# Gather stage of a graph network: passes of four groups, the last dot product ahead of the next rows' wait, the join moved out of the tail

## What was changed

The loop of every engine in the gather stage now holds four groups in its body, with one mixer tile per body. In the first half of the passes a mixer tile is scaled, squared and stored; then the factor's chain runs once; in the second half each tile is loaded again with its tile of x, joined on VectorE and stored. The tail loads the joined tile alone. On VectorE the comparison with the sources is split into its halves, which stand between dot1, dot2 and dot3, and dot3 stands ahead of factor. GpSimd issues one nop for four gathers where it issued four.

```diff
-def ring_steps(eng, finish, *stages):
+def ring_steps(eng, finish, middle, join, *stages):
-    def step(it, end=None):
+    def step(it, hook, u):
         for k in range(TP):
             for f, lag in stages:
                 ...
-            if end:
-                finish(end[0], end[1] + k)
-    def two(j, end):
-        for q in range(2):
-            step(2 * j + q, (j - 1, TP * q) if end else None)
-    step(0)
-    step(1)
-    two(1, True)
-    with eng.Fori(2, NT + 1) as j:
-        two(j, True)
-    finish(NT, 0)
-    with eng.Fori(NT + 1, NS // TP // 2) as j:
-        two(j, False)
-    if NS // TP % 2:
-        step(NS // TP - 1)
+            hook(u, k)
+    step(0, nothing, 0)
+    step(1, nothing, 0)
+    step(2, finish, 0)
+    with eng.Fori(1, NT) as u:
+        step(u + 2, finish, u)
+    step(NT + 2, middle, 0)
+    step(NT + 3, join, 0)
+    with eng.Fori(1, NT) as u:
+        step(u + (NT + 3), join, u)
+    with eng.Fori(2 * NT + 3, NS // TP) as it:
+        step(it, nothing, 0)
...
             # GpSimd, gather
+                pool.nop(nofuse=True)
                 for t in range(TP):
-                    pool.nop(nofuse=True)
                     pool.indirect_dma_start(y[k][:, t], ...
...
             # SyncE, beside the passes
+            def join(u, g):
+                if g == 2 and (not isinstance(u, int) or u):
+                    sp.wait_ge(ft, u + NT)
+                    sp.dma_start(e.mix_d[bass.ds((u - 1) * P, P), :], mix_t).then_inc(ft_st, 16)
+                if g == 3 and (not isinstance(u, int) or u < NT):
+                    sp.wait_ge(ft_st, 16 * u + 16 * NT)
+                    sp.wait_ge(ft_sq, NT)
+                    sp.dma_start(mix_t, e.mix_d[bass.ds(u * P, P), :]).then_inc(ft_ld, 16)
+                    sp.dma_start(x_t, io["x"][bass.ds(u * P, P), :]).then_inc(ft_ld, 16)
...
             # VectorE
+            def middle(_, g):
+                ...   # dl = min(tanh(norm), MAXN) / norm, from the tail
+            def join(u, g):
+                if g == 2:
+                    dve.wait_ge(gam_v, 7)
+                    dve.wait_ge(ft_ld, 32 * u + (16 * NT + 32))
+                    dve.scalar_tensor_tensor(out=mix_t, in0=mix_t, scalar=col(dl, u), in1=x_t, op0=ALU.mult,
                                              op1=ALU.add).then_inc(ft, 1)
-            ring_steps(dve, finish, (dot1, 1), (sources, 0), (dot2, 1), (factor, 0), (dot3, 1), (vectors(0), 0),
+            ring_steps(dve, finish, middle, join, (dot1, 1), (sources(0), 0), (dot2, 1), (sources(1), 0), (dot3, 1), (factor, 0), (vectors(0), 0),
                        (raised(0), 0), (top, 0), (vectors(1), 0), (raised(1), 0))
...
             # ScalarE: finish (the square) at g == 3; middle: sqrt and tanh for the factor
...
             # tail, SyncE
-                sp.dma_start(raw(e, i), io["x"][i * P:(i + 1) * P, :]).then_inc(x_ld[i % NX], 16)
-                sp.dma_start(mixed[:, i % NX], e.mix_d[i * P:(i + 1) * P, :]).then_inc(x_ld[i % NX], 16)
+                sp.dma_start(raw(e, i), e.mix_d[i * P:(i + 1) * P, :]).then_inc(x_ld[i % NX], 16)
             # tail, VectorE
-            def joined(i):
-                dve.wait_ge(x_ld[i % NX], X0 + 32 * (i // NX + 1))
-                dve.scalar_tensor_tensor(out=raw(e, i), in0=mixed[:, i % NX], scalar=col(dl, i), in1=raw(e, i),
-                                         op0=ALU.mult, op1=ALU.add).then_inc(xm, 1)
```

More of the change, by code:

```diff
@@ L139, in ring_steps, with nothing @@
                 f(NS // TP - 1, k - lag + TP)
+def nothing(*_):
+    pass
 def steps(eng, n, step):
@@ L1209, in phase_gather @@
     io = e.io
-    mix_t, bres = ar.take(D), ar.take(D)
+    mix_t, x_t, bres = ar.take(D), ar.take(D), ar.take(D)
     junk = ar.take(D // 2).bitcast(BF16)
-    nf2, o2, gam = (e.stat[:, k] for k in (3, 9, 10))
+    nf2, o2, gam, dl, th = (e.stat[:, k] for k in (3, 9, 10, 6, 7))
     ft_ld, ft, ft_sq, ft_st, gam_v, gam_a = (S(n) for n in (
-        "mix_ld", "mix_scaled", "mix_square", "mix_restored", "gam_vec", "gam_act"))
-    def nothing(*_):
-        pass
+        "mix_ld", "mix_changed", "mix_square", "mix_restored", "gam_vec", "gam_act"))
     def blocks(k):
@@ L1242, in finish @@
             def finish(u, g):
-                if g == 0 and (not isinstance(u, int) or u):
+                if g == 2 and (not isinstance(u, int) or u):
                     sp.wait_ge(ft, u)
                     sp.dma_start(e.mix_d[bass.ds((u - 1) * P, P), :], mix_t).then_inc(ft_st, 16)
-                if g == 1:
+                if g == 3 and (not isinstance(u, int) or u < NT):
                     free(sp, ft_st, 16 * u)
@@ L1249, in finish @@
                     sp.dma_start(mix_t, e.mix_d[bass.ds(u * P, P), :]).then_inc(ft_ld, 16)
-            ring_steps(sp, finish, (load, 0))
-            sp.wait_ge(ft_st, 16 * NT)
+            def middle(_, g):
+                finish(NT, g)
+            def join(u, g):
+                if g == 2 and (not isinstance(u, int) or u):
+                    sp.wait_ge(ft, u + NT)
+                    sp.dma_start(e.mix_d[bass.ds((u - 1) * P, P), :], mix_t).then_inc(ft_st, 16)
+                if g == 3 and (not isinstance(u, int) or u < NT):
+                    sp.wait_ge(ft_st, 16 * u + 16 * NT)
+                    sp.wait_ge(ft_sq, NT)
+                    sp.dma_start(mix_t, e.mix_d[bass.ds(u * P, P), :]).then_inc(ft_ld, 16)
+                    sp.dma_start(x_t, io["x"][bass.ds(u * P, P), :]).then_inc(ft_ld, 16)
+            ring_steps(sp, finish, middle, join, (load, 0))
+            join(NT, 2)
+            sp.wait_ge(ft_st, 2 * NT * 16)
         @block.gpsimd
@@ L1262, in gather @@
                 free(pool, dot_rdy, s + 1 - TP)
+                pool.nop(nofuse=True)
                 for t in range(TP):
-                    pool.nop(nofuse=True)
                     pool.indirect_dma_start(y[k][:, t], None, e.y_d, bass.IndirectOffsetOnAxis(
                         ap=pay[k][:, t, DST:DST + 1].bitcast(U32), axis=0)).then_inc(y_in[k][t], 16)
-            ring_steps(pool, nothing, (gather, 0))
+            ring_steps(pool, nothing, nothing, nothing, (gather, 0))
         @block.vector
@@ L1276, in _, with sources, compare @@
             dve.wait_ge(pl_ld, PLAN * 16 + 16)
[L1278 to L1283, removed]
+            def sources(h):
+                own_t = slice(2 * h, 2 * h + 2)
+                def compare(it, k):
+                    s = TP * it + k
+                    if h == 0:
+                        dve.wait_ge(pay_ld[k], 32 * it + 32)
+                        free(dve, summed, 2 * (s + 1 - TP))
                     dve.scalar_tensor_tensor(out=hot[k][:, own_t],
@@ L1288, in sources @@
                                              op0=ALU.add, op1=ALU.is_equal).then_inc(hot_rdy, 1)
+                return compare
             def factor(it, k):
@@ L1346, in finish, with middle @@
             def finish(u, g):
-                if isinstance(u, int) and u == NT:
-                    return
-                if g == 0:
+                if g == 2:
                     dve.wait_ge(ft_ld, 16 * u + 16)
                     dve.scalar_tensor_tensor(out=mix_t, in0=mix_t, scalar=col(gam, u), in1=bres, op0=ALU.mult,
+                                             op1=ALU.add).then_inc(ft, 1)
+            def middle(_, g):
+                if g == 1:
+                    dve.wait_ge(gam_a, 2)
+                    link(dve.tensor_scalar(nf2, nf2, MIN_NORM, None, ALU.max))
+                    link(dve.reciprocal(dl, nf2))
+                if g == 3:
+                    dve.wait_ge(gam_a, 3)
+                    link(dve.tensor_scalar(th, th, MAXN, None, ALU.min))
+                    link(dve.tensor_tensor(dl, dl, th, ALU.mult))
+            def join(u, g):
+                if g == 2:
+                    dve.wait_ge(gam_v, 7)
+                    dve.wait_ge(ft_ld, 32 * u + (16 * NT + 32))
+                    dve.scalar_tensor_tensor(out=mix_t, in0=mix_t, scalar=col(dl, u), in1=x_t, op0=ALU.mult,
                                              op1=ALU.add).then_inc(ft, 1)
@@ L1400, in finish, with middle @@
                     act.activation(junk, mix_t, ACT.Square, accum_out=col(nf2, u)).then_inc(ft_sq, 1)
+            def middle(_, g):
+                if g == 0:
+                    act.wait_ge(ft_sq, NT)
+                    act.activation(nf2, nf2, ACT.Sqrt).then_inc(gam_a, 1)
+                if g == 2:
+                    act.wait_ge(gam_v, 4)
+                    act.activation(th, nf2, ACT.Tanh).then_inc(gam_a, 1)
             act.activation(o2, o2, ACT.Sqrt).then_inc(gam_a, 1)
-            ring_steps(act, finish, (older, 1), (dot, 0), (newer, 1))
+            ring_steps(act, finish, middle, nothing, (older, 1), (dot, 0), (newer, 1))
             evict(2 * NS - 1)
@@ L1434, in window @@
                     clear(e.ring[:, bass.ds(then, 512)])
-            ring_steps(pe, nothing, (window, 0))
```

(24 more changed lines are left out.)

## The program it belongs to

```python
xn = layernorm(x)
# messages: per edge, the features of the node dst, times edge weights w and edge attributes sh
m0a = wA * es * sh0
m0b = wD * einsum('eud,ed->eu', ev, sh1) * INV_SQRT3     # the dot product of three parts
m1a = wB * es * sh1 ;  m1b = wC * ev * sh0
ns, nv = segment_sum(m, src)                              # sum over the edges of each node
g  = normalised(linear(ns, nv) / sqrt(deg) + self part)
# mixer: its last step maps ft (with a bias) back into the ball: tanh(|ft|) * ft / |ft|, capped
x1 = x + g + mixer(xn)
x  = x1 + experts(layernorm(x1))
```

## Baseline

| | |
|---|---|
| time, median of 3 runs | 4965.39 us (4959.66 to 4965.74) |
| the profiled execution's own time | 4972.04 us |
| its span | 4970.2 us |
| busy: PE / DVE / ACT / POOL | 85% / 76% / 65% / 67% |
| mean granted TensorE clock | 0.964 |
| indirect gathers on GpSimd (L1265) | 1712, mean 975 ns |
| gather stage | about 2160 to 4445 us of the span |

### One profiled run, no edit

The page is one execution under the profiler, slowest core; times in us unless marked ns, Lnnn a source line. Parts: engine busy times, 40 slices in busy tenths (PEclk is TensorE's granted clock), DMA queues, the critical chain, the costliest instruction groups (busy, mean ns, idle before and its releaser), DMA issues. The chain is left out here.

```text
span 4970.2 us, 105953 instructions
## 1 busy us (share of the span) xinstructions
PE 4241.5 (85%) x16332; PEld 2309.7 (46%) x16333; DVE 3783.1 (76%) x9505; ACT 3243.4 (65%) x10357; POOL 3341.9 (67%) x3494
## 2 busy tenths in 40 slices
PE   4888899878888888768888888888888888889898
PEld 3676555566666666522222222222222322236566
DVE  7666666778888888768888888888888888869223
ACT  5454343378888888457777777777777777767222
POOL 4777777777777777767777777777777777752500
PEclk9999999999999999979999999999999999999999
DMA  4444444444444444356667776767777777754000
GB/s 135 133 158 155 150 149 153 141 139 137 137 136 136 135 136 137 115 177 204 202 202 205 205 205 203 206 201 207 203 207 205 205 207 206 204 165 139 30 17 27
DMA packets 511293, 796.31 MB, mean 160 GB/s; under 512 B 167272, under 2 KB 283880, under 8 KB 510957
## 3 DMA queue, kind: packets, MB, share of 16 engines
q0 software_dynamic: 159744, 441.38, 26.4%
q1 hardware_dynamic: 351212, 351.88, 26.1%
HBM read 524.47 MB, written 268.45 MB: 160 GB/s over the span
## 5 line engine op out<-in xcount | busy, mean ns | idle before, releaser
L1265 POOL DMA_INDIRECT region_c<-y_d,scratch x1712 | 1668.9, 975 | 639.2 <-issue 426.2
L1430 PE MATMUL ring<-region_c,scratch 128*128 128x512 f32 x3424 | 1769.6, 641 | 311.0 <-DVE region_c L1343 307.8
L536 POOL DMA_INDIRECT sorted_d<-scratch x1616 | 1570.0, 972 | 550.7 <-issue 498.2
L1430 PEld LDWEIGHTS ring<-region_c,scratch 128*128 128x128 f32 x3424 | 599.4, 195 | 959.9 <-issue 959.9
L1042 PE MATMUL ring<-scratch 128*128 128x256 f32 x3232 | 880.6, 398 | 191.2 <-DVE scratch L627 104.9
L1373 ACT ACTIVATE bank<-region_c,scratch 128x64 f32<-128x64 f32 x3424 | 959.7, 303 | 31.5 <-DMA region_c<-y_d,scratch 30.9
L1382 ACT ACTIVATE acc<-ring x857 | 505.1, 589 | 570.0 <-PE ring L1430 312.7
L1042 PEld LDWEIGHTS ring<-scratch 128*128 128x128 f32 x3232 | 576.4, 192 | 445.5 <-DVE scratch L627 157.3
L1373 ACT ACTIVATE scratch<-region_c,scratch 128x64 f32<-128x64 f32 x1712 | 575.1, 336 | 0.0
L1306 DVE TENSOR_TENSOR region_c<-region_c,scratch 128x384 f32<-128x384 f32 x856 | 468.8, 548 | 0.0
L1320 DVE TENSOR_TENSOR region_c<-bank,scratch 128x384 f32<-128x384 f32 x856 | 468.7, 548 | 0.0
(11 more groups left out here) (307 smaller groups left out, 6427.6 us busy)
## 6 DMA issues: line engine op xcount, KB each, us to landing
scratch<-sorted_d SPq DMA_DIRECT2D x856, 262.0 KB
region_c<-y_d,scratch POOLq DMA_INDIRECT x1712
sorted_d<-scratch POOLq DMA_INDIRECT x1616
region_c<-conv_d SPq DMA_DIRECT2D x49, 384.0 KB
conv_d<-acc SPq DMA_DIRECT2D x72, 256.0 KB
scratch<-mix_d SPq DMA_DIRECT2D x98, 128.0 KB
scratch<-in_a_dram SPq DMA_DIRECT2D x101, 64.0 KB
y_d<-acc SPq DMA_DIRECT2D x49, 128.0 KB
```

The source lines that it names most:

```text
L536: pool.indirect_dma_start(e.sorted_d, bass.IndirectOffsetOnAxis(ap=idx[:, slot:slot + 1], axis=0), rows[:, slot], None).then_inc(put[slot] ...
L1265: pool.indirect_dma_start(y[k][:, t], None, e.y_d, bass.IndirectOffsetOnAxis(ap=pay[k][:, t, DST:DST + 1].bitcast(U32), axis=0)).then_inc( ...
L1430: mm = pe.matmul(e.ring[:, bass.ds(now, 512)], hot[k][:, t], msg[k][:, t], start=False, stop=(t % 2 == 1), skip_group_check=True)
```

## Forecast, written ahead of the run

The prediction took GpSimd's gathers to pace the gather stage, with knock-on waits from ScalarE's stop; 84 + 25 + 12 - 8 = 113 us saved gave 4850 us, range 4775 to 4930.

## Measured

The edit saved 2.5% of the run time.

| | before | after |
|---|---|---|
| median time | 4965.57 us (4959.66 to 4966.75) | 4843.26 us (4838.05 to 4844.55) |
| ratio to before, 95% interval | | 0.9754 [0.9737, 0.9771] |
| span of the profiled execution | 4970.2 us | 4841.4 us |
| mean granted TensorE clock | 0.964 | 0.979 |
| gather stage, first gather's start to the last one's | 2295.2 us | 2193.7 us |

The kernel is 122 us faster. In the two spans, 101.5 us of the 128.8 us come from the gather stage and 19.9 us from behind it; the rest lies ahead of the first gather, in a stage that was not changed.

What follows compares the result with a forecast made beforehand.

Steps and rivals of the forecast that it cites:

- What bounds the stage: Gather stage: GpSimd paces it with four indirect gathers and their gaps, about 5.0 of 5.36 us a group; the rest is knock-on.
- ScalarE's stop is instructions fetched again: Head of ScalarE's gather-stage loop: about 5 us every eight groups, read as code fetched again; half the body should end it.
- The rival: ScalarE's loop jump: stop paid at every jump whatever the body's length, about 5.6 us a group, 5060 us; chance of slower 0.12.
- The dot product ahead of the wait: VectorE, gather stage: last dot product before the wait for the next rows lets TensorE start earlier; no size of its own.
- The 84 us that GpSimd's waits held: Gather stage: GpSimd's waits beyond its usual 0.31 us gap, 74 us in 2000, can come back, about 84 us over the stage.
- The nops, 25 us: Gather stage: three of four nops a group leave GpSimd; estimated at 77 us, of which 25 us were counted.
- The tail, 12 us for the joins that leave VectorE: Tail: 49 joins of 0.47 us leave busy VectorE, but TensorE follows at once, so half of 23 us, 12 us.
- The joins in the gather stage, 8 us: Gather stage: the joins, 49 extra stores and 98 loads now fall there and cost perhaps 8 us.

## Looking back

### Why the prediction was right in its time, and where its steps missed

The time was forecast at 4850 us, from 4775 to 4930 us, and measured at 4843 us. The main cause of the 122 us is that ScalarE no longer stops for some 5 us at the head of each pass of its loop; with short passes alone the kernel took 4889.36 us against 4954.58 us (66 us by the ratio), and ScalarE's longest gap without a releaser fell from 5.7 to 0.6 us. The second cause is VectorE's new order, which is worth 49 us once that stop is gone (0.9853 with the old order, 0.9754 with the new) and 13 us while it is there. Together they take out the time in which GpSimd, whose gathers pace the stage, waited for buffers.

- **What bounds the stage: right.** It was said that GpSimd paces the gather stage at about 5.0 us a group, and that the rest is waits passed on from one engine to the next. After the change a gather and its gap take 1.29 us, 5.16 us a group, and nearly no gap is longer than the usual 0.31 us.
- **ScalarE's stop is instructions fetched again, and goes with a shorter body: right.** With the passes short, the stops of 4.3 to 6.0 us are gone and the instruction queue's packets fell from 301 to 62. With ScalarE's loop alone made wide again, the stop and the packets came back in the first of its two long loops (4.6 to 7.5 us in every pass; 103 packets in 900 us) and not in the second, and the rate followed: 5.43 us a group in the first, 5.13 us in the second, where the changed kernel has 5.10 and 5.13 us. The Trainium skill's page "Runtime: NRT & Kernel Launch", section "Instruction fetch mechanics", says that a taken branch whose target lies outside the engine's current window of instructions forces a fetch of the target before execution goes on. The trace agrees: packets on the instruction queue and the stop go together, 301 packets in the whole run with it and 62 without; that the stop is the fetch itself rests on this. Half the body was expected to be short enough, and it was; how long a body may be was not tried, and a loop of eight groups without the squares did not stop either.
- **The rival, that each of twice as many jumps costs 5 us (5060 us): refuted.** In passes of four groups ScalarE's longest gap without a releaser is 1.5 us and its longest wait for TensorE 1.7 us. The rival's bound of 5.6 us a group had no row behind it: ScalarE was busy 665.89 us in 668 gathers before, 4.0 us a group, and with 5 us on every four groups that makes 5.25 us.
- **The dot product ahead of the wait: named, but not sized.** The sum gave it no term of its own; the 84 us that GpSimd could win back stood for it and for the stop together. The runs split the stage's gain: short passes alone took 65.5 us from it, and the new order on top of them some 41 us (2235.0 to 2193.7 us, with the joins in the stage) to 51 us (2229.7 to 2178.5 us, with the joins in the tail). The order alone, without short passes, took only 15.6 us: VectorE's wait for gathered rows fell by 43 us and its wait for ScalarE rose by 40 us.
- **The 84 us that GpSimd's waits held: mis-sized, 98 us.** The term counted only two releasers of GpSimd's gaps. Over all of them the waits were 85 us in 2000 us above the usual gap, 98 us over the stage, and after the change none is left above it; all GpSimd's idle time between gathers fell from 639.2 to 541.2 us, with the joins already in the stage.
- **The nops, 25 us: wrong, no cost shows.** With four nops a group again the kernel took 4843.17 us against 4843.26 us, or 0.9763 against 0.9754 of the kernel before, within the intervals. That a fifth of the 0.31 us gap was the nops' had no row behind it.
- **The tail, 12 us for the joins that leave VectorE: the size was near (20 us), the path wrong.** It was said that VectorE, busy 60 of 60 us, would be relieved and that TensorE, busy 57.7, would be the limit at once. With the joins put back into the tail and the rest of the change kept, VectorE was again busy 25 of 25 us, and yet the stretch behind the last gather was only 3.0 us longer. TensorE, for its part, was not at its limit: it did 379 matmuls in 60 us before and 182 in 25 us after, 15% more in the same time. The gain came with another rhythm of the tail. VectorE's wide residual sum took 704 ns in the kernel before, beside an operation of GpSimd, and 408 ns in the kernel with the join still in the tail. The Trainium skill's page "SBUF — State Buffer", section "SBUF: two separate sides", says that VectorE's operations with two operands in SBUF and GpSimd's operations that read SBUF hold a shared pair of ports one at a time, for a whole instruction. The trace agrees in the direction: the pair of residual sums took 0.98 us where GpSimd's 0.66 us operation fell into it and 0.60 us where it didn't, a delay of 0.38 us. Moving the joins is one way into the shorter rhythm: with short passes and VectorE's old order the stretch was 531.4 us with the joins in the tail and 514.2 us without. Short passes and the new order together are another. Why the engines enter the tail in the one rhythm or the other stays open.
- **The joins in the gather stage, 8 us: of that order, not measured closely.** With the joins back in the tail the stage took 2178.5 us instead of 2193.7 us, and with VectorE's old order it took 2229.7 us without the joins and 2235.0 us with them: 5 to 15 us, where the changed kernel and the one with four nops, of the same time, differ by 7.9 us in the stage. With the joins back in the tail the whole time was 4837 us (0.9766 of the kernel before), not to be told from 4843 us (0.9754): next to the rest of the change, the joins' move adds nothing that shows.

So the sum came out by errors that cancel. For the gather stage it had 84 + 25 - 8 = 101 us, and 101.5 us were measured; but the nops' 25 us were none, and the waits less the joins gave all of it where 76 us were counted. That this came out even is luck. In the profiled executions the tail gave 8 us more than its 12, and 7 us came from ahead of the first gather, for which the sum had no term.

### What to carry to other kernels

A gap without a releaser that comes once in each turn of a loop, with packets on the instruction queue beside it, points to the loop's own code being fetched again, also where the profile puts some of these gaps down to another engine; here shortening the body of the loops removed it, and the packets showed that it worked. Price a reordering against the stop that its time would run into: the same edit was worth 13 us with another engine stopping and 49 us without. Where the engine that sets the pace has a usual gap, count only what its waits have above that gap, over all of their releasers. An engine that is busy nearly all of the time need not be at its limit: TensorE at 96% did 15% more matmuls in the same time once the rhythm around it changed.

### What the runs showed of the hardware that was not expected

- Two loops of ScalarE with eight groups in the body differ: the one with the squares stopped for 4.6 to 7.5 us in each pass, the one without them never for 3 us.
- A nop in front of an indirect gather costs nothing that can be measured: the usual gap between gathers is 0.30 to 0.31 us with four nops a group and with one.
- A VectorE operation of 128 x 192 took 704 ns on the average where GpSimd worked beside it and 408 ns where it did not, in the same tail code.
- TensorE's mean granted clock was 0.95 in the gather stage's first half before and 1.00 after; in the kernel with ScalarE's loop wide again it was 0.94 in the half with the stops, in which TensorE waited up to 4.3 us at a time, and 0.99 in the other. These are means over stretches at the upper of the clock's two levels, 2.4 GHz, and shorter ones at the lower, 1.2 GHz. With VectorE's new order alone the clock was 0.94 too, and the kernel was 13 us faster all the same. Whether the higher clock carries a part of the gain in the other kernels was not tried by itself.
